# The first image's patches and embedding weights in three transfers and not in two

### What does this kernel compute?

```python
patches = patchify(images)                                  # (n, 196, 768)
hidden = jnp.einsum('npd,hd->nph', patches, W_lin) + b_lin  # (n, 196, 192)
h = concatenate([cls, hidden, txt])                         # 325 tokens of 192
h = h + attn(layernorm(h))
h = h + ffn(layernorm(h))                                   # shared expert + 2 of 3 routed
```

### What was edited?

`once` is split into three pieces of two contraction steps each. Each piece has a transfer and a semaphore of its own, and TensorE runs the matmuls of both tiles of tokens for one piece after another. The layout of image 4 over image 1's columns follows, and so does the host's packing.

```diff
-HALF_KT = KT // 2
-HALF_COLS = HALF_KT * (DIM + SEEN)
+PIECES = 3
+PIECE_KT = KT // PIECES
+PIECE_COLS = PIECE_KT * (DIM + SEEN)
...
-            sp.dma_start(halves[:, 0], first[:, 0]).then_inc(s_half[0], 16)
-            sp.dma_start(halves[:, 1], first[:, 1]).then_inc(s_half[1], 16)
+            for j, loaded in enumerate(s_piece):
+                sp.dma_start(pieces[:, j], first[:, j]).then_inc(loaded, 16)
             sp.dma_start(const[:], constants).then_inc(s_const, 16)
...
-            sp.dma_start(own_x, x_cols[2].rearrange("p (j k) c -> p j (k c)", j=2)).then_inc(s_x[3], 16)
+            sp.dma_start(own_x, x_cols[2].rearrange("p (j k) c -> p j (k c)", j=PIECES)).then_inc(s_x[3], 16)
...
-                for j, loaded in enumerate(s_half):
+                for j, loaded in enumerate(s_piece):
                     pe.wait_ge(loaded, 16)
                     for t, n in enumerate((P, SEEN1)):
-                        for i in range(j * HALF_KT, (j + 1) * HALF_KT):
+                        for i in range(j * PIECE_KT, (j + 1) * PIECE_KT):
                             last = mm(ps[0:n, EMBED_BANK + t, 0:DIM], x_part(0, i, slice(t * P, t * P + n)),
                                       w_tok_part(i), i == 0, i == KT - 1)
```

More of the change, by code:

```diff
@@ L193, in build @@
         once = sb("once", [P, KT * DIM + KT * SEEN])
-        halves = once[:].rearrange("p (j c) -> p j c", c=HALF_COLS)
-        own_x = halves[:, :, HALF_KT * DIM:]
+        pieces = once[:].rearrange("p (j c) -> p j c", c=PIECE_COLS)
+        own_x = pieces[:, :, PIECE_KT * DIM:]
         wa_hi = sb("wa_hi", [P, W_ROWS], F32R)
@@ L255, in build @@
         s_v1 = ctx.enter_context(nc.semaphore("second_v_evicted"))
-        s_half = [ctx.enter_context(nc.semaphore(f"embed_half_{j}_loaded")) for j in range(2)]
+        s_piece = [ctx.enter_context(nc.semaphore(f"embed_piece_{j}_loaded")) for j in range(PIECES)]
         s_rows = ctx.enter_context(nc.semaphore("raw_rows_loaded"))
@@ L465, in w_tok_part @@
         def w_tok_part(j):
-            at = j % HALF_KT * DIM
-            return halves[:, j // HALF_KT, at:at + DIM]
+            at = j % PIECE_KT * DIM
+            return pieces[:, j // PIECE_KT, at:at + DIM]
         def x_part(b, j, cols):
@@ L474, in x_part @@
                 return apart_x[b][:, j, cols]
-            at = HALF_KT * DIM + j % HALF_KT * SEEN
-            return halves[:, j // HALF_KT, at + cols.start:at + cols.stop]
+            at = PIECE_KT * DIM + j % PIECE_KT * SEEN
+            return pieces[:, j // PIECE_KT, at + cols.start:at + cols.stop]
         def q_doubled_at(m, b):
@@ L606, in embed_tile, with embed_pieces @@
                 return last
-            def embed_halves():
-                for j, loaded in enumerate(s_half):
+            def embed_pieces():
+                for j, loaded in enumerate(s_piece):
                     pe.wait_ge(loaded, 16)
                     for t, n in enumerate((P, SEEN1)):
-                        for i in range(j * HALF_KT, (j + 1) * HALF_KT):
+                        for i in range(j * PIECE_KT, (j + 1) * PIECE_KT):
                             last = mm(ps[0:n, EMBED_BANK + t, 0:DIM], x_part(0, i, slice(t * P, t * P + n)),
@@ L1085, in _ @@
             pe.wait_ge(s_clear, 2)
-            embed_halves()
+            embed_pieces()
             for n in range(LOAD_STEPS):
@@ L2062 @@
                                 rot_sin.reshape(P, -1), b_router], axis=1)
-    w_tok, x_cols = w_tok.reshape(P, 2, HALF_KT * DIM), x_cols.reshape(CORES, BATCH, P, KT, SEEN)
-    firsts = [np.concatenate([w_tok, x_cols[c, 0].reshape(P, 2, HALF_KT * SEEN)], axis=2) for c in range(CORES)]
+    w_tok, x_cols = w_tok.reshape(P, PIECES, PIECE_KT * DIM), x_cols.reshape(CORES, BATCH, P, KT, SEEN)
+    firsts = [np.concatenate([w_tok, x_cols[c, 0].reshape(P, PIECES, PIECE_KT * SEEN)], axis=2) for c in range(CORES)]
     shared = {"w_rows": w_rows, "w_ffn": w_ffn, "w_down": w_down, "constants": constants}
```

### What did one profiled run look like?

How to read it: one execution, slowest core, us unless ns; L and a number is a source line. 1 busy time by engine, 2 the same in 40 slices (tenths; PEclk the granted TensorE clock), 3 DMA queues, 4 the chain that set the end, 5 groups by cost and what they waited for, 6 DMA issues and landing times.

```text
span 237.7 us, 4669 instructions; the slowest of 8 cores (235.0 to 237.7 us)
## 1 busy us (share of the span) xinstructions
PE 225.9 (95%) x1769; PEld 201.2 (85%) x1769; DVE 163.3 (69%) x451; ACT 129.3 (54%) x268; POOL 95.7 (40%) x144
## 2 busy tenths in 40 slices
PE   4899999989999999999999999999999999999994
PEld 1768979869797887999978879999888698999994
DVE  6047999958659864799855548798555467456694
ACT  2044869766838874553857844456666412266500
POOL 7020206013947740263395511643655202039920
PEclk9999999999999999999999999999999999999999
DMA  6999705001450000000340000002400000100001
GB/s 139 296 304 307 254 1 141 32 3 39 129 204 0 0 3 1 3 0 0 92 121 0 4 0 4 0 0 79 134 0 3 3 0 0 46 0 0 0 4 42
DMA packets 7030, 14.19 MB, mean 60 GB/s; under 512 B 1484, under 2 KB 4832, under 8 KB 6880
## 3 DMA queue, kind: packets, MB, share of 16 engines
q1 hardware_dynamic: 5984, 11.89, 16.0%
q0 software_dynamic: 1024, 2.00, 3.5%
HBM read 8.89 MB, written 1.00 MB: 42 GB/s over the span
## 4 chain that ended last, share of the span: by engine, by line
PE 78%; DVE 7%; ACT 6%; DMA 4%; issue 2%; POOL 2%; DVEq 0%; ACTq 0%; POOLq 0%
PE ps L570 73%; PE ps L574 4%; DMA once<-in_first 2%; DMA qt_up<-qt_up 1%; ACT probs L1188 1%; ACT wide L1168 1%; DVE qk_split L1714 1%; PE ps L894 1%; ACT qt_up L1159 1%; ACT qt L1159 1%; DVE stats L1634 1%; POOL rstd L1438 1%; DVE rotated L1708 1%; ACT once L1176 1%; ACT wf L1159 1%
## 5 line engine op out<-in xcount | busy, mean ns | idle before, releaser
L570 PE MATMUL ps<-xt,wf 128*128 128x326 f32 (+1 forms) x480 | 81.6, 326 | 1.1 <-ACT qt_up L1159 0.6
L570 PEld LDWEIGHTS ps<-xt,wf 128*128 128x128 f32 (+1 forms) x480 | 68.8, 188 | 7.7 <-issue 4.1
L1566 DVE SCALAR_TENSOR_TENSOR once<-once,ps 128x326 f32<-128x326 f32 x48 | 23.6, 492 | 30.8 <-ACT once L1176 30.7
L570 PE MATMUL ps<-w_down_s,ht 128*128 128x192 f32 (+1 forms) x228 | 39.9, 328 | 0.0
L1188 ACT ACTIVATE probs<-ps 128x792 f32<-128x792 f32 (+1 forms) x48 | 31.4, 668 | 15.1 <-PE ps L570 14.7
L570 PEld LDWEIGHTS ps<-w_down_s,ht 128*128 128x128 f32 (+1 forms) x228 | 35.0, 175 | 1.4
L1176 ACT ACTIVATE once<-ps 128x326 f32<-128x326 f32 x48 | 21.2, 442 | 21.1 <-PE ps L570 20.9
L1573 DVE TENSOR_TENSOR ht<-once,ps 128x326 f32<-128x326 f32 x48 | 23.8, 495 | 1.6
L1430 POOL TENSOR_TENSOR probs<-probs,const 128x512 f32<-128x512 f32 x17 | 20.2, 1190 | 11.2 <-ACT probs L1188 11.1
L1168 ACT ACTIVATE wide<-h,rstd 128x192 f32<-128x192 f32 (+1 forms) x30 | 14.4, 519 | 10.6 <-POOL rstd L1442 10.5
L489 POOL DMA_DIRECT2D qt<-qt x16 | 8.9, 557 | 26.9 <-ACT qt_up L1159 25.7
(11 more groups left out here) (182 smaller groups left out, 436.5 us busy)
## 6 DMA issues: line engine op xcount, KB each, us to landing
ht<-in_w_ffn SPq DMA_DIRECT2D x2, 768.0 KB, 10.1
raw_apart<-in_w_ffn SPq DMA_DIRECT2D x2, 768.0 KB, 14.1
kt<-kt SPq DMA_DIRECT2D x16, 81.5 KB, 2.7
probs<-in_x_cols SPq DMA_DIRECT2D x2, 591.0 KB, 9.6
once<-in_first SPq DMA_DIRECT2D x2, 583.5 KB, 6.8
w_down_s<-in_w_down SPq DMA_DIRECT2D x1, 1152.0 KB, 7.5
probs<-in_w_rows SPq DMA_DIRECT2D x1, 772.0 KB, 8.1
out<-o SPq DMA_DIRECT2D x4, 192.0 KB
```

What stands on the lines that cost most here:

```text
L570: return nc.tensor.matmul(dst, lhs, rhs, start=first, stop=last)
L1566: v.scalar_tensor_tensor(out=gated[:, k % 2, :], in0=tanh_g[:, k % 2, :], scalar=1.0, in1=ps[:, unit_banks(k, b)[0], 0:COLS], op0=ALU.add, ...
```

### How long did it take before?

| what | value |
|---|---|
| time, median of 3 runs | 241.19 us (241.03 to 241.46) |
| profiled execution, its time / its span (slowest core, 3) | 239.64 us / 237.7 us |
| spans of cores 0 to 7 | 235.4, 237.4, 235.0, 237.7, 235.9, 236.0, 237.2, 236.2 us |
| mean granted TensorE clock, every core | 1.000 |
| TensorE busy on core 3 | 225.9 us, 95% of the span |
| `once<-in_first`: transfers, KB each, us from issue to landing | 2, 583.5, 6.8 |
| `probs<-in_x_cols` (images 2 and 3) | 2, 591.0, 9.6 |
| chain of waits, core 3: `once<-in_first` | from 0.74, 5.81 us |
| chain of waits, core 3: matmuls of image 1 | from 6.68, 6.15 us |

### What did the forecast say?

TensorE was taken to bound the kernel's start, through image 1's embedding on the slowest core; 1.1 of at most 1.4 us was counted: 241.19 - 1.1 = 240.1 us, range 239.3 to 241.4.

### What happened to the run time?

Run time went down by 0.69%.

The kernel became faster: 238.87 us (238.59 to 239.88, 5 runs) beside 241.46 us for the kernel before (241.03 to 242.01), a ratio of 0.9931, 95% interval 0.9901 to 0.996. (The quotient of the two medians alone is 0.9893; the ratio with the interval is the more cautious of the two.) In a second series on another occasion it was 0.9899 (0.987 to 0.9928). In some executions the cores of one die (0 to 3 or 4 to 7) or of both had a mean granted TensorE clock of only 0.82 to 0.92; such dies are called disturbed here, the ratios leave these executions out (13 of 17 with two more warming matmuls, against 4 of 33 of the kernel before beside them), and of their cores only those on undisturbed dies are counted.

The account below looks back on a forecast made before the run.

Parts of the forecast that it names:

- The slowest cores run the first half slowly after a gap; closing it is what pays: Image 1's embedding: core 3 idles 1.82 us, then runs its first half at about half of core 4's rate.
- Cores that are not late gain nothing, since they wait for image 2's patches: Start of image 2: an early core waits for its patches, 0.55 us on core 4, so fast cores gain nothing.
- The slowest core can gain at most 1.4 us, and 1.1 is to be taken: Start of image 2's turns, core 3 against core 4: 18.70 - 17.27 = 1.4 us at most, 1.1 us of it counted.
- Some core may begin slowly again, which is why 1.1 us was taken: Start of image 1: some core may well begin slowly again, so 1.1 of the 1.4 us was taken.
- The first third lands 0.8 us earlier: First transfer of image 1: 389 KB and not 583.5, so it comes an estimated 0.8 us earlier.
- The last third lands at about 9.0 us and image 1 ends near 10.5: End of image 1's embedding: 8 records of 0.18 us follow the last landing; over 2 us earlier at the fast rate.
- The third transfer delays what is queued behind it by 0.5 us: Transfer queue: with one more transfer ahead, constants, weights and image 2 land 0.5 us later on all cores.
- the rival: Strongest way to slower: gaps between three short groups slow TensorE, and later transfers cost 0.5 us, giving 241.8 us; slower 0.10.

### Why was the prediction right in direction and too small in size?

The main cause of the outcome: in the kernel before, image 1's first half landed at 6.5 to 7.0 us on some cores, TensorE had idled 1.7 to 2.2 us by then, and on three of eight cores it ran that half at half rate (6 records in 2 us where another core ran 12); they ended image 1 at 12.35 to 12.71 us, and the slowest of 8 cores is what counts. With thirds TensorE begins at 4.66 to 5.10 us on every core, and image 1 ends by 11.54. With the thirds kept and only the beginning put back to the second third, the kernel took 241.0 us, ratio 0.9997 (0.9973 to 1.0021). With the halves kept and only two warming matmuls more to fill the gap, the cores of an undisturbed die (mean granted clock 0.997 or more) ran the 24 records of image 1 in about 4.1 us and 3 of 72 cores were over 237.5 us, against 59 of 248 of the kernel before; its time stayed unclear (ratio 0.9976, 0.9927 to 1.0024).

Point by point:

- *The slowest cores run the first half slowly after a gap; closing it is what pays.* Right, by the two runs above. What it had wrong is that a shorter gap lets core 3 *keep* the fast rate: its four warming records had run at 1.9 ns a column, half rate, so there was none to keep, and in the changed kernel it still took 3.82 us for its first 16 records, where 2.9 are enough. Beginning early lets the slow records pass sooner; core 5, with no gap at all, ran about ten of them and still ended image 1 at 10.95. By the Trainium skill, TensorE: Matmul & The Clock Gate, section "What's actually happening", the array's clock is gated to half in its default state and recent activity releases it; the trace agrees in the two rates, 12 records against 6 in 2 us, and in the slow warming records at the very start, while its column of granted clock read 1.00 there.
- *Cores that are not late gain nothing, since they wait for image 2's patches.* Right: on core 4, the embedding ended at 10.75 and not 11.09 us, yet image 2 began at 15.69 and not 15.23. All eight cores now wait for that transfer.
- *The slowest core can gain at most 1.4 us, and 1.1 is to be taken.* This is the term that was mis-sized. Measured were 241.46 - 238.87 = 2.6 us (ratio 0.9931, that is 1.7 us of 241.19) and, in another series, 1.0%, 2.4 us. The 1.4 us are the distance of core 3 to core 4 in one execution, and that execution was a mild one: it took 239.64 us with a slowest core of 237.7, while the median of the runs was 241.19. Over 29 undisturbed executions the slowest core of the kernel before was 238.7 us in the median, up to 240.1, and 236.7 in the changed kernel, 2.0 us less. The table of the kernel before had the hint: 239.64 beside 241.19.
- *Some core may begin slowly again, which is why 1.1 us was taken.* Slow beginnings there were, but they cost little: 2 of 76 cores were over 237.5 us. The median, 238.87 us, is below the range's low end of 239.3, while 0.9931 of the 241.19 from which the prediction started is 239.5 and inside it.
- *The first third lands 0.8 us earlier.* Too little: on core 3 TensorE began 1.6 us earlier, and on core 1, which had been the latest at 7.03, 2.1 us. The estimate took a rate of transfer and left out that the first half's landing was scattered over cores, from no later than 4.67 to 7.03 us; with thirds it is 5.10 at the latest.
- *The last third lands at about 9.0 us and image 1 ends near 10.5.* On core 3 the last third began at 10.14 and image 1 ended at 11.54. The eight last records took 1.57 us, near the 8 x 0.18 = 1.44 of the forecast; the landing was later. It cost nothing because image 2 was not there before.
- *The third transfer delays what is queued behind it by 0.5 us.* Near enough, on the cores that had been on time: in the profile after, image 2 began 0.15 to 0.95 us later on the five of them (0.6 in the mean), though its transfer was issued only 0.3 us later (core 0: 5.14 us and not 4.71), and their spans are 0.3 to 0.9 us longer. On the late cores the issue came no later, 5.26 against 5.16 us in the mean over all eight, and image 2 had not been what they waited for. So the rival named a real cost, but its 241.8 us (by its own terms 241.19 + 0.5 = 241.7) took it as paid by the slowest core, which gained more than that.

The issues of SyncE on core 0, kernel before and then the changed one:

```profile
4.71 0.42 SPq L520 DMA_DIRECT2D probs<-in_x_cols  x1
```
```profile
5.14 0.42 SPq L521 DMA_DIRECT2D probs<-in_x_cols  x1
```

### What carries over to other kernels?

Where the slowest of several cores is the metric, look at each core's timeline and at the spread over executions before sizing a gain: a stretch that is late on some cores only is worth the distance between a typical and a late core over many runs, not that of the one profiled. Count the matmul records in a stretch to see TensorE's rate (the column of granted clock did not show it at the start of this kernel), and look for the idle gap ahead of a slow group; an earlier small piece of data, or matmuls whose result is not used, closes it. Then ask which transfer ends the next wait, because it caps what the earlier start can give: here all that lay before image 2's landing was free.

### What did the runs show of the hardware that was not expected?

**The two cores of a pair loaded at unequal rates at the start, and with the weights and patches in thirds they did not.** In the kernel before, the stretch from 1.9 to 5.0 us shows one core of each of the pairs 0/1, 2/3, 4/5 and 6/7 at 279 to 300 GB/s and the other at 202 to 215. Stretches as above, the last number is GB/s; cores 4 and 5, kernel before:

```profile
core 4: us, PE busy (x) PEld busy (x) DVE busy (x) ACT busy (x) POOL busy (x), PEclk, DMA share, GB/s
1.90:5.00 3.10, 2.93 (x4) 1.18 (x4) 2.67 (x3) 0.32 (x2) 3.04 (x2) 1.00 0.92 215
...
core 5: us, PE busy (x) PEld busy (x) DVE busy (x) ACT busy (x) POOL busy (x), PEclk, DMA share, GB/s
1.90:5.00 3.10, 2.93 (x4) 1.17 (x4) 2.67 (x3) 0.32 (x2) 3.04 (x2) 1.00 1.00 300
```

The same cores in the changed kernel:

```profile
core 4: us, PE busy (x) PEld busy (x) DVE busy (x) ACT busy (x) POOL busy (x), PEclk, DMA share, GB/s
1.90:5.00 3.10, 2.93 (x4) 1.17 (x4) 2.67 (x3) 0.32 (x2) 3.04 (x2) 1.00 0.94 230
...
core 5: us, PE busy (x) PEld busy (x) DVE busy (x) ACT busy (x) POOL busy (x), PEclk, DMA share, GB/s
1.90:5.00 3.10, 3.06 (x6) 1.85 (x7) 2.67 (x3) 0.32 (x2) 3.04 (x2) 1.00 0.99 248
```

The four cores at the lower rate (1, 3, 4, 6) are the four whose first half landed at 6.5 us or later. In a kernel with the halves and one more warming matmul it was other cores, 0, 3, 4 and 7, again one of each pair, at 202 to 215. In four executions with thirds in the layout all cores had 230 to 275 GB/s. By the Trainium skill, DMA: Bandwidth & Descriptors, section "Measured", when both cores of a memory domain stream, each gets roughly half of its bandwidth; the kernel with halves does not agree in its first 5 us (215 against 300), the one with thirds nearly does (230 against 248), and the measurement decides. A row of the first transfer has 4,668 bytes with halves and 3,112 with thirds (583.5 and 389 KB over 128 rows). The number of transfers is not what evens out the pair: with two transfers again, of one third and of two thirds, the cores had 232 to 275 GB/s. Whether the shorter row of the first one does it was not tried.

**The rate after a gap was not a function of the gap alone.** Cores 4 and 6 of the kernel before had both run their warming records at half rate and then idled 1.67 and 1.68 us; one went on at the full rate and the other at half. With two transfers, of one third and of two thirds, the cores divide by how they had run the third, if not strictly shown, since most of the gaps differ too. Core 4, which ran all of it at half rate, came out of its gap at the full rate:

```profile
4.74 2.90 PE L571 MATMUL ps<-once 128*128 128x192 f32 x8
9.73 2.87 PE L571 MATMUL ps<-once 128*128 128x192 f32 x16 [2.10 <-DMA once<-in_first]
```

So did cores 0 and 1 (2.77 us for the third, gaps of 1.41 and 1.25) and core 6 (2.11 us, 1.53). The four cores that had reached the full rate early in the third (2, 3, 5 and 7, in 1.65 to 1.83 us) came out of gaps of 1.89 to 2.27 us at half rate, and on these alone the granted clock fell, to 0.59 in the mean from 8.3 to 12.5 us, where the other four read 1.00. In these traces the column shows the fall from the full rate, and not the half rate before the full one was first reached.
